# Second rounding of the quantised linears moved from VectorE to GpSimd, ahead of the bias add of the same tile

## What was changed

The second rounding runs on GpSimd, which does it for a tile just before that tile's bias add; tiles 0 and 1 are rounded before GpSimd waits for the bias row. The instruction, its buffers, its two waits and its semaphore stay the same. VectorE keeps the magnitude, the scaling and the add to X.

```diff
             @block.gpsimd
             def _(g):
-                g.wait_ge(*sem["fbd"].dma(1))
-                for tt in range(NTT):
+                def round2(tt):
+                    g.wait_ge(*sem["r1"].at(tt + 1))
+                    if tt >= 2:
+                        g.wait_ge(*sem["tr"].at(tt - 1))
+                    g.tensor_scalar(out=xq(tt), in0=xf(tt), scalar1=-MAGIC, scalar2=None, op0=ALU.add, op1=ALU.bypass
+                                    ).then_inc(sem["xn"].h)
+
+                def bias(tt):
                     g.wait_ge(*sem["xf"].at(tt + 1))
                     g.tensor_tensor(out=xrow(tt), in0=xrow(tt), in1=BB[:, :], op=ALU.add).then_inc(sem["bb"].h)
+
+                round2(0)
+                round2(1)
+                g.wait_ge(*sem["fbd"].dma(1))
+                bias(0)
+                bias(1)
+                for tt in range(2, NTT):
+                    round2(tt)
+                    bias(tt)
...
-                def round2(tt):
-                    v.wait_ge(*sem["r1"].at(tt + 1))
-                    if tt >= 2:
-                        v.wait_ge(*sem["tr"].at(tt - 1))
-                    v.tensor_scalar(out=xq(tt), in0=xf(tt), scalar1=-MAGIC, scalar2=None, op0=ALU.add, op1=ALU.bypass
-                                    ).then_inc(sem["xn"].h)
...
                 amax(0)
                 amax(1)
-                round2(0)
                 amax(2)
-                round2(1)
                 for tt in range(NTT):
-                    if tt + 2 < NTT:
-                        round2(tt + 2)
                     if tt + 3 < NTT:
                         amax(tt + 3)
                     post(tt)
```

## What the kernel has to compute

```python
def _layernorm(x, eps=1e-5): ...
def _quantize_per_token(x):                      # also per channel for the weight
    amax = clip(max(abs(x), axis=-1), 1e-8, None)
    scale = amax / 127.0
    return clip(round(x / scale), -128, 127), scale

def _L0_ffn_ref(x, weight, bias):
    w_q, w_scale = _quantize_per_channel(weight)
    x_q, x_scale = _quantize_per_token(x.reshape(-1, 1024))
    return (x_q @ w_q.T) * x_scale * w_scale.T + bias

x = x + attn_a(_layernorm(x))     # Nystrom attention
x = x + _L0_ffn_ref(_layernorm(x), weight, bias)      # stage "pb"
x = x + attn_b(_layernorm(x))     # two transformer layers
x = x + _L0_ffn_ref(_layernorm(x), weight, bias)      # stage "pd"
```

## Where the time went without the edit

| what | value |
|---|---|
| time, median of 3 runs (lowest to highest) | 3050.66 us (3049.17 to 3191.06) |
| the profiled execution: its own time, its span | 3050.54 us, 3049.0 us |
| span of the 8 cores in it | 3025.2 to 3049.0 us |
| PE / ACT / DVE / POOL busy, whole span | 88% / 56% / 28% / 8% |
| VectorE busy from 499 to 582 us (stage pb) | 70.46 of 83.00 us, TensorE 60.28, ScalarE 53.03, GpSimd 39.61 |
| VectorE busy from 2960 to 3049 us (stage pd) | 75.61 of 89.00 us, TensorE 68.32, ScalarE 42.69, GpSimd 39.34 |
| second rounding on VectorE, 32 times: least, median, most | 681, 686, 2831 ns |
| TensorE's waits for the second rounding | 35.7 us in pb, 50.7 us in pd |

### Profiler output for the unedited kernel

The page is one execution under the profiler, slowest core; times in us unless marked ns, Lnnn a source line. Parts: engine busy times, 40 slices in busy tenths (PEclk is TensorE's granted clock), DMA queues, the critical chain, the costliest instruction groups (busy, mean ns, idle before and its releaser), DMA issues. The chain is left out here.

```text
span 3049.0 us, 59797 instructions; the slowest of 8 cores (3025.2 to 3049.0 us)
## 1 busy us (share of the span) xinstructions
PE 2683.5 (88%) x24176; PEld 1422.5 (47%) x24176; DVE 849.4 (28%) x1767; ACT 1708.3 (56%) x1916; POOL 229.1 (8%) x175
## 2 busy tenths in 40 slices
PE   0799967659999997899999959999997899999947
PEld 0467633245555554544444435555554454444423
DVE  3333355852222220410100252222220320100248
ACT  4321225659999999542032048999999453023034
POOL 1100002200000000001000100000000001101113
PEclk9999978879999999999999979999999999999979
DMA  9900012232111101146756721211101045755842
GB/s 216 70 2 2 2 29 63 104 39 33 26 23 26 26 12 29 18 66 69 73 77 72 70 32 29 33 23 25 24 18 29 1 83 70 76 75 70 108 120 104
DMA packets 268460, 157.74 MB, mean 52 GB/s; under 512 B 212512, under 2 KB 249632, under 8 KB 268064
## 3 DMA queue, kind: packets, MB, share of 16 engines
q0 software_dynamic: 242864, 92.28, 28.7%
q1 hardware_dynamic: 25328, 61.63, 6.5%
HBM read 214.71 MB, written 18.88 MB: 77 GB/s over the span
## 5 line engine op out<-in xcount | busy, mean ns | idle before, releaser
L1358 ACT ACTIVATE XTMPF<-cpsS_l,cNEGC 128x1024 bf16<-128x1024 f32 x1024 | 1043.5, 1148 | 4.6 <-PE cpsS_l L1317 3.5
L1502 PE MATMUL dpsH_l<-XNFM,WBUF 128*128 128x512 bf16 x2048 | 442.7, 379 | 3.5 <-PEq L1075 3.5
L1301 PE MATMUL cpsV_l<-cVB_l,XTMPF 128*128 128x65 bf16 x8192 | 416.7, 195 | 1.7 <-ACT XTMPF L1358 1.7
L1301 PEld LDWEIGHTS cpsV_l<-cVB_l,XTMPF 128*128 128x128 bf16 x8192 | 300.8, 98 | 219.1 <-issue 219.1
L1252 PE MATMUL cpsp_l<-XNFM,WBUF 128*128 128x512 bf16 x1024 | 309.9, 383 | 16.7 <-DMA WBUF<-bwq 16.7
L1502 PEld LDWEIGHTS dpsH_l<-XNFM,WBUF 128*128 128x128 bf16 x2048 | 200.2, 98 | 244.6 <-issue 3.9
L1529 ACT ACTIVATE BIG<-dpsH_l,cB1C 128x512 bf16<-128x512 f32 x128 | 87.8, 687 | 367.4 <-PE dpsH_l L1502 367.4
L1562 DVE COPY SOFT<-dpsH_l 128x512 f32<-128x512 f32 x64 | 44.3, 692 | 824.6 <-PE dpsH_l L1515 819.3
L1515 PE MATMUL dpsH_l<-BIG,WBUF 128*128 128x512 bf16 x1024 | 231.4, 379 | 4.1 <-ACT cHID_l L1529 4.1
L1515 PE MATMUL dpsH_l<-cHID_l,WBUF 128*128 128x512 bf16 x1024 | 231.5, 379 | 0.0
L1316 PE MATMUL cpsS_l<-cQAB_l,cKAB_l 64*128 64x512 bf16 x512 | 196.9, 385 | 18.9 <-ACT XTMPF L1358 18.6
(11 more groups left out here) (265 smaller groups left out, 2959.7 us busy)
## 6 DMA issues: line engine op xcount, KB each, us to landing
WBUF<-bw POOLq DMA_DIRECT2D x64, 1024.0 KB, 11.4
X<-x SPq DMA_DIRECT2D x4, 2048.0 KB, 18.8
spill<-X SPq DMA_DIRECT2D x16, 512.0 KB, 2.6
cKBA_l<-cKAB_l SPq DMA_DIRECT2D x32, 256.0 KB, 3.7
XTMPF<-spill SPq DMA_DIRECT2D x16, 512.0 KB, 4.3
y<-X SPq DMA_DIRECT2D x16, 512.0 KB, 2.6
XNFM<-fw SPq DMA_DIRECT2D x4, 1024.0 KB, 17.2
BIG<-wqkv POOLq DMA_DIRECT2D x16, 256.0 KB, 26.8
```

The lines of the kernel that those rows point to most:

```text
L1301: m = t.matmul(psV[i // 4][:, (i % 4) * 65:(i % 4 + 1) * 65], ut(s)[:, i * 128:(i + 1) * 128], VB[h // 2 % 2][:, (h % 2) * 1040 + kb * 65: ...
L1358: sc.activation(out=ut(s), in_=psS[s % 2][:, :], func=AF.Exp, bias=CNEGC[:, c:c + 1], scale=0.125).then_inc(sem["exp"].h)
L1502: m = t.matmul(psH[k % 4][:, :], WBUF[:, o:o + 128], fm(c, half * 1024 + tg * 512, 512), start=(c == 0), stop=(c == NCH - 1))
```

## Forecast, written ahead of the run

VectorE was taken to pace both stages, waiting for GpSimd's bias in the first; 12 to 15 us back there, 2 us lost and some 5 gained in the last, about 17 us off 3050.7: 3034 us, range 3022 to 3052.

## On the chip

About level: a run takes 0.49% more time than it did.

The changed kernel takes 3061.33 us (median of 6 runs, 3057.71 to 3066.97) where the kernel before took 3049.91 us (median of 6) in the same comparison. The ratio is 1.0049, with a 95% interval of 1.0033 to 1.0064: some 15 us slower, inside 2%, and on the other side of the forecast 3034 us. The profiled execution after has a span of 3059.5 us on its slowest core.

The account below looks back on a forecast made before the run.

Parts of the forecast that it names:

- What bounds the stages before: Both stages: VectorE sets the pace, every 5.0 us in the last; 6.4 us in the first, its add waiting for GpSimd's bias.
- The price of the rounding on GpSimd: Second rounding moved to GpSimd: taken as 1.2 us, between 0.69 us and the bias add's 2.35 us, as it reads one operand.
- The sum of the three: Bias, rounding and add to X exclude each other, so a tile takes at least 2.35 + 1.2 + 1.23 = 4.8 us.
- The strongest way to the other side: Rounding costs GpSimd 2.35 us: tile at least 5.9 us, first stage unchanged, last loses 0.9 us on 12 tiles, about 3060 us.
- The fixed order in the last stage: GpSimd's rounding starts just before VectorE's add, delaying it some 0.9 us: turn 5.2 us, losing 2 us over 12 tiles.
- The heads of the stages: First tiles: the stretched second roundings on VectorE (2.83 us for 0.69) go; counted in the last stage as some 5 us.
- The tails: Last tiles got no term: first stage 16 tiles averaging 5.8 us, to about 5.0; last stage a loss over 12 tiles.

## Afterwards

### Why the prediction was wrong

**The main cause.** The move made GpSimd the engine that paces both stages. The rounding takes 2.76 us there (0.69 us on VectorE), the bias 2.35 us, and in most tiles the rounding also waits about 1.0 us for VectorE's add to X, which a bias holds up (recorded with up to 2.85 us for its 1.23). Together that is 6.03 us a tile. The last stage went from 5.00 to 6.03 us a tile (5.17 us for a few tiles on cores 0 to 3) and from 95.5 to 106.0 us; the first, already at 6.03 us a tile by an add that waited for the bias, went from 105.5 to 108.5 us. About 4 us of the loss in each stage fall on its last three tiles. With the add taking one operand from PSUM, so that it was never held up, a tile took 5.06 us and the two stages 22 us less than in the changed kernel. With the subtraction replaced by a plain copy of 1.03 us in the first stage, a tile there took 4.42 us and the stage 88.3 us instead of the 105.6 us before the change. The last stage was not run with a cheap rounding.

**What bounds the stages before: right.** I said that VectorE sets the pace, and that in the first stage its add waits for the bias on GpSimd. (Its turn there was mostly 6.03 us; the 6.4 us that I read was one of the longest.) Without the bias the old kernel had every add at 1.23 us, every rounding at 0.69 us, 5.0 us a tile in both stages and a ratio of 0.9929. The Trainium skill, SBUF — State Buffer, section "Who interferes with whom", says that a VectorE instruction with two SBUF inputs contends with a GpSimd instruction that reads SBUF, and one with at most one SBUF input outside the two-port modes does not. The traces agree: the add of two SBUF rows took up to 2.85 us, that of PSUM and SBUF halves 0.74 to 0.75 us, always.

**The price of the rounding on GpSimd: the step that failed.** I took 1.2 us, between 0.69 and 2.35 us, arguing that it reads one operand where the bias reads two. It measured 2.76 us, outside even the bounds I had drawn: the two-operand add was no upper bound for the one-operand subtraction. A plain copy of the same row on GpSimd takes 1.03 us, so the argument by operands holds for the copy and not for the subtraction of a constant. With that copy in the first stage 17 us came back there, where I had forecast 12 to 15 us for a rounding of 1.2 us: the way from the price to that stage's time was sound, the price was not. The Trainium skill, GPSIMD Engine Reference, section "Engine selection", calls one-input work on GpSimd roughly line-rate; the copy, 1.03 us for 1024 columns or about 1 ns a column, is near that here, the subtraction with 2.76 us is not.

**The sum of the three: right for one order, wrong as a lower bound.** I held that bias, rounding and add exclude each other, so that a tile takes at least their sum, 4.8 us by my price. With 2.76 us the same sum is 2.35 + 2.76 + 1.23 = 6.3 us. Where the add arrives during the bias, 6.03 us were measured, as the records overlap by 0.3 us: the add is over 1.09 us after the bias and not 1.23, the rounding ends 2.63 us after the add and not 2.76, and the next bias starts 0.03 us before that. Where the rounding comes just ahead of the add, it holds it up by 0.77 us only and the rest runs side by side: a tile took 5.17 us on cores 0 to 3, below the sum.

**The strongest way to the other side: close, in part by luck.** It took the rounding at 2.35 us and gave 5.9 us a tile, nothing in the first stage, 11 us lost in the last and 3060 us in all; the result was 3061.33 us. Its price was 0.4 us too low and its sum left out the overlap of 0.3 us, which nearly cancel. The way of thinking was the right one, and deserved more than a range that ended at 3052 us.

**The fixed order in the last stage: the order right, its size by luck.** I expected the rounding to start just before VectorE wants its add, and to hold it for some 0.9 us (what is left of 1.2 us after a lead of 0.3), 5.2 us a tile. With the bias taken away the rounding does start 0.12 us before the add, the add is recorded with 2.00 us for 1.23, and a tile takes 5.17 us. But the rounding lasts 2.77 us and holds the add up for only 0.77 us of them: a price too low and a hold taken for complete met in the right number. So with this instruction and this order the last stage could not have gained even without any bias. With the bias in, GpSimd has no idle time; on cores 4 to 7 the add arrives during the bias instead and goes first when that ends, and the rounding pays.

**The heads of the stages: wrong.** I counted 5 us back, since VectorE's rounding was stretched to 2.83 us there. Up to the third add the first stage got 1.1 us back and the last 0.3 us (means of the 8 cores). In the last stage on core 7 GpSimd's two biases of 2.34 us stand in its queue before the third tile's rounding, which itself was held up to 3.74 us.

**The tails: left out.** For the last stage I counted twelve tiles and nothing for the last ones, and for the first I took one mean turn for all sixteen. On the last three tiles of each stage VectorE had less to do and the old kernel's adds came 3.3 to 3.9 us apart. With the roundings in GpSimd's queue these last steps took 14.5 and 14.6 us instead of 10.6, 8 us over the two stages, more than half of the 13.5 us lost in them. With the plain copy of 1.03 us in GpSimd's queue in place of the subtraction they took 10.3 us in the first stage (cores 0 to 3), so there this loss too comes from the price of the instruction.

### What to carry to other kernels

- Price an instruction on GpSimd by the same instruction on GpSimd, in any trace. Operand count didn't order them here: an add of two rows 2.35 us, a subtraction of a constant from one row 2.76 us, a copy 1.03 us.
- Before work moves from VectorE to GpSimd, add up per tile everything on GpSimd plus every VectorE instruction that contends with it, and ask who comes first. Here the sum was 6.3 us and 6.03 us a tile were measured, or 5.17 us where the rounding came just ahead of the add; VectorE's turn in the last stage had been 5.00 us. So the move lost there, however idle GpSimd looked (8% busy).
- Count the first and last tiles by themselves. An engine that is through early at the end of a stage gives short turns there; here the move cost some 4 us a stage on three tiles.
- An instruction recorded at 2.85 us with others of its form at 1.23 us is waiting. Take its bare length off its end, and see which instruction of another engine ended then: here the bias. With one operand from PSUM instead of SBUF the halves of the add took 0.74 to 0.75 us each, whatever GpSimd did.

### What the runs showed of the hardware that I had not expected

- GpSimd's subtraction of a constant from a 128x1024 float32 row takes 2.76 us to bf16 and to float32 alike; the copy to bf16 takes 1.03 us at least.
- That subtraction did not shut VectorE's add out for its whole length. The add issued 0.12 us after it took 2.00 us, so it got going 0.77 us late, some 0.9 us into an instruction of 2.77 us, and the two ran side by side from there; the subtraction was not lengthened. The bias did shut it out nearly to its end: an add issued 0.58 us after the bias of 2.34 us was over 1.09 us after it. The Trainium skill, SBUF — State Buffer, section "SBUF: two separate sides", says of a VectorE instruction with two SBUF inputs and a GpSimd instruction that whichever starts first has the shared port pair for the whole instruction; that agrees with the bias and not with the subtraction. Why the subtraction lets go early was not tried.
- The same program settles into different orders on different cores: in the last stage 5.17 us a tile for a while on cores 0 to 3, where the rounding comes first and the add loses only 0.8 us, and 6.03 us on cores 4 to 7, where the add comes first.
